# Causal attention: three PSUM banks for scores and two for maxima, in place of two and three

## The edit

One more bank for the scores and one fewer for the maxima; both waits go by these constants, and nothing else changes.

```diff
     LEAD = 12
     AHEAD = LEAD * TPG
     RING = 8
-    BANKS = 2
-    MX_BANKS = 3
+    BANKS = 3
+    MX_BANKS = 2
```

## The program it belongs to

```python
x = L0_attn_hidden_states                     # 1 x 4096 x 512, float32
xn = _layernorm(x, axis=-1)
...
qkv = jnp.einsum('bsd,ed->bse', hidden_states, w_qkv) + b_qkv
...
q = q * cos + _rotate_half(q) * sin
k = k * cos + _rotate_half(k) * sin
scores = jnp.einsum('bhqd,bhkd->bhqk', q, k) / norm
scores = jnp.where(causal, scores, mask_value)
attn = jax.nn.softmax(scores, axis=-1)
out = jnp.einsum('bhqk,bhkd->bhqd', attn, v)
...
x = x + _L0_attn_ref(xn, ...) + _L0_ffn_ref(xn, ...)
```

## Where the time went without the edit

| | before |
|---|---|
| time, median of 3 runs (lowest to highest) | 3696.85 us (3682.61 to 3699.0) |
| the profiled execution's own time | 3703.61 us |
| span of the profiled execution | 3701.8 us |
| busy, TensorE / VectorE / ScalarE / GpSimd | 89% / 60% / 48% / 53% |
| score matmuls, line 981 | 2304, 443 ns each |
| maximum matmuls, line 972 | 2304, 409 ns each |
| exponentials, line 1107 | 2304, 567 ns each |
| reductions of maxima, line 1167 | 1792, 686 ns each |
| 1600 to 3600 us: weight loads of scores (line 981) waiting for an exponential | 514.5 us, 1041 times |
| the same stretch: weight loads of maxima (line 972) waiting for VectorE | 5.3 us, 2 times |

### Its profile

One profiled execution on the slowest core, in us unless ns is written; L12 is line 12 of the kernel. 1 busy time (PEld: TensorE's weight loads), 2 busy tenths in 40 slices (PEclk: granted clock), 3 DMA queues, 4 the chain that ended last, 5 costly groups with the idle time before them and its releaser, 6 DMA issues.

```text
span 3701.8 us, 65371 instructions
## 1 busy us (share of the span) xinstructions
PE 3302.1 (89%) x19316; PEld 1913.4 (52%) x19352; DVE 2208.0 (60%) x4902; ACT 1761.4 (48%) x3479; POOL 1977.8 (53%) x1277
## 2 busy tenths in 40 slices
PE   4767659999999799999988999989989898999998
PEld 3555548888888544444443444444444344444443
DVE  6888853333333366666655666656656566666663
ACT  3444433333333156555544555545555455555555
POOL 3454532222222166765856658657566565765866
PEclk9888879999999789999999999999999999999999
DMA  4746463111111322022120220202202022121100
GB/s 173 233 162 230 165 257 112 46 45 45 45 45 45 80 47 47 7 53 41 13 54 2 53 42 13 53 11 45 53 2 54 2 53 42 13 53 28 27 7 7
DMA packets 378991, 231.82 MB, mean 63 GB/s; under 512 B 336928, under 2 KB 336928, under 8 KB 367776
## 3 DMA queue, kind: packets, MB, share of 16 engines
q1 hardware_dynamic: 378656, 227.84, 24.0%
HBM read 139.20 MB, written 88.60 MB: 62 GB/s over the span
## 4 chain that ended last, share of the span: by engine, by line
PE 44%; DMA 7%; ACT 6%; POOL 4%; issue 3%; another core or an unknown queue 1%; DVE 1%; ACTq 0%; POOLq 0%; SPq 0%; DVEq 0%
PE st L981 16%; PE pv L997 12%; PE mx L972 8%; ACT p L1107 5%; DMA maxima<-nm 4%; PE sums L997 3%; POOL acc L1234 3%; DMA qst<-maxima 2%; PE misc L1039 2%; POOL acc L1250 1%; PE st L984 1%; PE misc L1047 1%; DMA vh<-v_heads 0%; DVE pmax L1167 0%
## 5 line engine op out<-in xcount | busy, mean ns | idle before, releaser
L1107 ACT ACTIVATE p<-st 128x512 f32<-128x512 f32 (+3 forms) x2304 | 1191.8, 567 | 1143.1 <-PE st L981 772.9
L1167 DVE TENSOR_REDUCE pmax<-mx 128x1 f32<-128x512 f32 x1792 | 1166.6, 686 | 676.7 <-PE mx L972 625.2
L981 PE MATMUL st<-qst,kst 98*128 98x512 f32 (+3 forms) x2304 | 1016.9, 443 | 160.9 <-ACT p L1107 71.0
L1234 POOL TENSOR_TENSOR acc<-acc,p 128x1024 f32<-128x1024 f32 x384 | 911.6, 2374 | 272.0 <-ACT p L1107 225.6
L972 PE MATMUL mx<-kst,qst 96*128 96x512 f32 (+3 forms) x2304 | 927.8, 409 | 35.9 <-DMA vh<-v_heads 23.3
L981 PEld LDWEIGHTS st<-qst,kst 98*128 98x128 f32 x2304 | 440.5, 191 | 894.6 <-ACT p L1107 607.8
L997 PE MATMUL pv<-p,vh 128*32 128x512 f32 (+3 forms) x4608 | 624.2, 580 | 0.1
L1234 POOL TENSOR_TENSOR acc<-p 128x1024 f32<-128x1024 f32 x112 | 266.3, 2378 | 427.1 <-PE misc L1039 299.8
L972 PEld LDWEIGHTS mx<-kst,qst 96*128 96x128 f32 x2304 | 458.5, 199 | 69.2 <-issue 23.7
L1250 POOL TENSOR_TENSOR acc<-acc,p 128x512 f32<-128x512 f32 x448 | 387.8, 866 | 171.2 <-ACT p L1107 110.8
L671 PE MATMUL gu<-m_x_hi,wt 128*128 128x512 f32 x1024 | 399.8, 390 | 24.5 <-DMA wt<-w_ternary 24.5
(11 more groups left out here) (116 smaller groups left out, 3333.2 us busy)
## 6 DMA issues: line engine op xcount, KB each, us to landing
qst<-qk_split SPq DMA_DIRECT2D x48, 512.0 KB
kst<-qk_split SPq DMA_DIRECT2D x48, 512.0 KB
qk_split<-e_hi SPq DMA_DIRECT2D x64, 256.0 KB, 2.0
qk_split<-e_lo SPq DMA_DIRECT2D x64, 256.0 KB, 2.2
wq<-w_mlp SPq DMA_DIRECT2D x9, 1536.0 KB, 9.5
w_ternary<-wqo SPq DMA_DIRECT2D x8, 1536.0 KB, 6.4
wt<-w_ternary SPq DMA_DIRECT2D x7, 1536.0 KB, 22.0
xg<-x SPq DMA_DIRECT2D x9, 1024.0 KB, 11.8
```

Source lines behind the costliest of these rows:

```text
L981: last = pe.matmul(bank[:, w], kst[b][0:ROWS + MROWS, kb * P:(kb + 1) * P], qst[b][0:ROWS + MROWS, g * G + w.start:(g + 1) * G], start=Tru ...
L1107: act.activation(probs(r, quad, j), st[(TPG * r + j) % BANKS][:, w], ACT.Exp, scale=SCALE).then_inc(p_ready, 1)
L1167: dve.reduce_max(parts[:, t, kc:kc + 1], bank[:, 0:w], axis=AX.X).then_inc(mx_read, 1)
L1234: own.step(pool.tensor_tensor(out, a, b, ALU.add))
```

## Measured

The edit cost 1.4% of the run time.

The changed kernel took 3741.76 us (median of 4 runs, 3732.69 to 3757.99), against 3694.7 us (4 runs) for the kernel before on the same chip: ratio 1.0138, 95% interval [1.0095, 1.0181]. It is slower by 47 us.

A forecast was written before the change was run, and what follows sets the result against it. Attention was taken as bound by TensorE's fixed order and what its next matmul waits for. 3697 + 35 (steps) + 42 (closings) = 3774, rounded to 3770 us; range 3680 to 3835 us, 8 times in 10.

The forecast's parts named there:

- The wait moves from ScalarE to VectorE: In each step, score 2 stops waiting for exponential 0 (0.22 us lost); maxima 2 and 3 wait for reductions 0 and 1.
- The step ends 0.06 us later: At a step's end, maximum 3 waits for reduction 1 and starts at 2517.83 against 2517.77 before.
- 35 us for 576 steps: Over all 576 steps, the 0.06 us by which each step ends later costs 35 us.
- Closings, 42 us: VectorE closing a group holds its bank 0.66 us longer than a plain reduction; half shows, 128 x 0.33 us = 42 us.
- The way to a faster kernel that was named: VectorE releases banks early, half of 0.22 us before score 2 stays gained: 3634 us; chance of over 0.5% faster 0.15.

## Looking back

### Why the prediction was right

**The main cause.** With two maxima banks TensorE, whose order is fixed, waits for VectorE's plain reductions before the third and fourth maximum of a step, and this costs a little more than the wait for ScalarE that the third score bank took away: in steps without masked chunks, with the value products directly behind the maxima, score 2 comes 0.27 us earlier, and the value products all the same 0.08 us later (medians; chunks are counted from 0). A run with two maxima banks and still only two score banks cost 1.63%, about as much as the whole change (1.38%); and when the plain reductions read half the columns (423 ns in place of 687), the same change made the kernel 1.5% faster than the kernel before with full reductions, while halving them without the change altered nothing (ratio 1.0016).

**The wait moves from ScalarE to VectorE: right. The step ends 0.06 us later: right in size, in part by luck.** The prediction read this off one step: score 2 loses 0.22 us to exponential 0, and reduction 1 would release maximum 3 at 0.06 us past its old start. In steps without masks or closings the measured median is +0.06 us, in those with value products directly behind the maxima +0.08. But the 0.06 us arise elsewhere: maximum 3 does not start later in the records (2.12 us after score 0, against 2.14). It now starts together with its weight load, which before was hidden behind the preceding matmul, and what follows it comes some 0.43 us later, not 0.32. The start times of the maxima alone would have shown no loss. Three sizes in the forecast were a little off and cancelled. The step that it read had maximum 3 at 2.10 us, where the median is 2.14. A release takes 0.05 us, not the 0.09 that it got by dividing a merged line evenly (exponential 0 has a record of its own that ends at 2516.89, not 2516.86). And the restart of a blocked matmul, 0.11 us, was not in it.

The Trainium skill, page "Perfetto Trace Analysis", section "Optimization Strategy", says that the same gap repeated on the engine that should be saturated can mean too few buffers. The trace agrees: in 2000 us the weight loads of the maxima waited for the plain reductions 724 times after the change and once (0.3 us) before it.

**35 us for 576 steps: somewhat too much for the steps that it described.** The median stands, but of the 251 steps without masks or closings, the 240 without long waits lost 10.1 us, 0.042 us each; times 576 that is 24 us.

**Closings, 42 us: the term that was mis-sized.** The prediction took half of the 0.66 us by which a closing holds its bank longer, 0.33 us for each of 128. Measured, steps with a closing and those right behind it lost 7.1 + 15.5 = 22.6 us in 220 steps, of which 220 x 0.042 = 9.2 us would be lost in any step: some 13 us. The bank that a closing holds was hardly ever waited for: a closing is the last maximum of its step, so with two banks its bank is next wanted by the second maximum of the next step, behind the value products, and of 123 closings only 11 had TensorE waiting there; in the median that maximum came 1.05 us after the closing had ended. The steps behind a closing lose more (0.14 us) for another reason: in those without masked chunks maximum 3 comes at 2.12 us after the change, as in all other steps, but score 2 had less of a wait to lose, since before the change it started 1.27 us after score 0, against 1.34 in steps away from closings (medians).

**Two terms were left out.** Steps with masked score chunks lost 0.17 us each, not 0.06. Score 2 had less of a wait to lose there: it came 0.10 us earlier (1.34 to 1.24 us after score 0, medians of the 31 such steps with four full maximum chunks), against 0.27 in steps without masks, while maximum 3 came 0.22 us later (2.03 to 2.25). That is 10.8 us in 78 steps, 7.5 us more than ordinary steps would lose. And the 48 maximum chunks ahead of the first step took 38.2 us in place of 33.9.

**The sum** was 35 + 42 = 77 us on 3697, rounded to 3770, and came out at +47 us (1.38%). The terms as measured are 43.5 us in the steps without long waits and 4 us ahead of them; the 16 us that 23 steps with long waits gave back are left out, so this agreement with 47 us is looser than it looks. Direction and mechanism were right, and the excess lies in the closings and in the 35 us, against the two terms left out.

**The way to a faster kernel that was named** was that VectorE releases its banks early enough for half of the wait before score 2 to stay gained, 3634 us. It did not happen with reductions of 0.69 us, and did with reductions of 0.42 us: there the change itself was worth 60 us, which is the size named (576 x 0.11 = 63 us). The condition was named rightly, and VectorE's rows decided against it.

### What to carry to other kernels

When one engine issues two interleaved streams in a fixed order, follow both rings (the banks that each stream uses in turn) through one step before moving a buffer from one to the other. In the two cases measured here the bank was worth more at the consumer with the longer time per chunk: at VectorE with 0.69 us against ScalarE's 0.57, and at ScalarE once VectorE's was cut to 0.42. And a wait removed upstream is worth nothing if the next instruction in order meets a later one. Test this by taking the bank away without giving it elsewhere, and by shortening the suspected consumer with and without the change. In the records, look at the start of the instruction behind a blocked matmul, not at its own start, since the restart costs too.

### What the runs showed that was not expected

With the full reductions, an empty PSUM bank cost nothing measurable: with seven banks in use (two for scores, two for maxima) the ratio was 1.0163 [1.0134, 1.0191], with all eight and three for scores 1.0138 [1.0095, 1.0181], and the median lengths of their steps were equal to 0.01 us. The Trainium skill, page "Perfetto Trace Analysis", section "Matmul Optimizations", advises to use all 8 PSUM banks for the most parallelism; here the eighth was worth 1.6% as a third maxima bank and nothing measurable as a third score bank, so the measurement puts a condition on that advice.

A matmul that was blocked delays its successor beyond the wait itself: in the changed kernel the value products start 0.43 us after the blocked maximum 3 (median), in the kernel before, where maximum 3 was not blocked, 0.32 us. The blocked matmul's record starts with its weight load (both 2451.69), while in a stream the weight load runs 0.23 us ahead (2450.15 for the matmul at 2450.38).

Halving the columns of a reduction from 512 to 256 took its time from 687 to 424 ns, not to half. If the rest goes with the columns, 0.16 us of it does not depend on them (2 x 424 - 687 = 161 ns), an estimate from these two lengths.
